# Attention network: sums inverted one head later, six decoder tiles ahead, and the experts' 32 bytes of padding out

## What was changed

In the encoder the sums of a head go to a layout of 128 partitions x 1024 (`by_side`), are inverted in eight pieces during the next head, and VectorE multiplies the features with them as it takes them out of PSUM. GpSimd's divisions and its copies of the last head's inverses are gone. One part of the MLP (`lower`) moves to `xn`, six decoder tiles are made ahead instead of four, the decoder's near tiles use eight half buffers instead of four, and GpSimd makes the first eight of them between the first and the second four additions. An exponential on two values is put behind the square root. In the experts' phase, the unused buffer `half_line` (8 x 4 bytes on each partition) is taken out.

```diff
@@ -778,7 +778,6 @@
         b1_sb, b2_sb = k.b1_sb, k.b2_sb
-        sb("half_line", [P, 8])
         w1_hi, w1_lo = sb("w1_hi", [P, KC, F], F32R), sb("w1_lo", [P, KC, F], F32R)
@@ -1397,8 +1396,8 @@
     QN = N // CH
-    PIECES = 16
-    IC = N // PIECES
+    PIECES = 8
+    IC = N // 2 // PIECES
     TAIL = 4
@@ -1414,13 +1413,20 @@
-        lower, upper = g.edge[:, 4:6, :], g.edge[:, 6:8, :]
-        last_inv = k.xn
+        upper = g.edge[:, RING - 2:RING, :]
+        lower = lambda q, c: k.xn[:, 4 * q:4 * q + 4, c * P:(c + 1) * P]
+        EARLY = RING - 2
+        inv = g.inv[:].rearrange("p c (a t) -> p (c a) t", a=2)
+        NEAR_D = 2 * NEAR
+        near_d_of = g.near[:].rearrange("p n (s d) -> p (n s) d", s=2)
+        by_side = lambda t: t.rearrange("p (i s t) -> p i s t", s=2, t=HC)
+        by_chunk = lambda t: t.rearrange("p (i t) -> p i t", t=HC)
...
@@ -1455,7 +1461,7 @@
                     if j == 0 and h >= 2:
-                        pe.wait_ge(features_free, h - 1)
+                        pe.wait_ge(features_free, 2 * (h - 1))
                     pe.wait_ge(near_e, h * NT + j + 1)
@@ -1493,7 +1499,7 @@
                 for j in range(NT):
-                    if h == 0 and j == 11:
+                    if h == 0 and j == 12:
                         back(1)
@@ -1509,7 +1515,7 @@
                         half = slice(i % 2 * DH, i % 2 * DH + DH)
-                        ins = t.matmul(ps[half, h % 2, i * CH:(i + 1) * CH], g.near[:, j % NEAR, 0:DH], edge[:, i * CH:(i + 1) * CH],
+                        ins = t.matmul(ps[half, h % 2, i * CH:(i + 1) * CH], near_d_of[:, j % NEAR_D, :], edge[:, i * CH:(i + 1) * CH],
                                        start=(j == 0), stop=(j == NT - 1))
@@ -1531,12 +1537,10 @@
             def tanh_dec(n):
-                if n < 4:
+                if n < EARLY:
                     act.wait_ge(free_e, H * NT - RING + n + 1)
-                elif n < 6:
-                    act.wait_ge(elu_ready, len(pieces))
-                elif n < 8:
-                    act.wait_ge(emb_ready, len(pieces))
+                elif n < RING:
+                    act.wait_ge(emb_ready, QN * (n - EARLY + 1))
                 else:
@@ -1558,7 +1562,7 @@
                 exp_of(n, tanh_e, exp_e)
-            for n in (0, 2):
+            for n in range(0, EARLY, 2):
                 tanh_dec(n)
@@ -1566,16 +1570,16 @@
                 s.activation(part(k.xnT, q, 0), part(k.xnT, q, 0), ACT.Identity, scale=scale[:, 0, 0:1], bias=shift[:, 0, 0:1]).then_inc(x_act, 1)
+            act.wait_ge(near_e, H * NT)
+            act.wait_ge(std_ready, 1)
+            s.activation(std[:, 1, :], std[:, 0, :], ACT.Exp).then_inc(exp_table, 1)
             for i in range(QN + 2):
                 mlp_out(i)
             root(2, (1, slice(0, 1)))
             for i in range(QN + 2, 2 * QN):
                 mlp_out(i)
-            tanh_dec(4)
-            tanh_dec(5)
-            exp_of(4, tanh_d, exp_d)
             root(3, (1, slice(1, 2)))
-            for n in range(6, H * C, 2):
+            for n in range(EARLY, H * C, 2):
                 tanh_dec(n)
@@ -1583,44 +1587,40 @@
             p = nc.gpsimd
-
-            def divide(rows, hp, heads):
-                pool.wait_ge(inverted, (heads - 1) * PIECES)
-                pool.wait_ge(features_free, heads)
-                p.tensor_tensor(k.xnT[rows, hp, :], k.xnT[rows, hp, :], g.inv[rows, hp, :], ALU.mult).then_inc(divided, 1)
 
             for n in range(H * NT):
                 h, j = divmod(n, NT)
                 if n >= NEAR:
                     pool.wait_ge(free_e, n - NEAR + 1)
                 p.tensor_copy(g.near[:, j % NEAR, 0:DH], k.xn[:, j, h * DH:(h + 1) * DH]).then_inc(near_e, 1)
-                if (h, j) == (3, NEAR):
-                    divide(slice(0, P), 0, 2)
-            divide(slice(0, DH), 1, 3)
-            pool.wait_ge(divided, 2)
-            for i in range(QN):
-                pool.wait_ge(last_ready, i + 1)
-                for side in range(2):
-                    cols = slice(i * CH + side * HC, i * CH + (side + 1) * HC)
-                    p.tensor_copy(g.inv[DH:2 * DH, 1, cols], last_inv[side * DH:(side + 1) * DH, i, :]).then_inc(inv_kept, 1)
-                    pool.wait_ge(inv_kept, 2 * i + side + 1)
-            for i, (q, c) in enumerate(pieces):
+
+            def add_x(i):
+                q, c = pieces[i]
                 pool.wait_ge(elu_ready, i + 1)
+                if i == 0:
+                    pool.wait_ge(x_act, QN)
                 p.tensor_tensor(part(upper, q, c), part(upper, q, c), part(k.xnT, q, c), ALU.add).then_inc(sum_ready, 1)
-                if i == QN - 1:
-                    pool.wait_ge(x_act, QN)
-            for n in range(H * NT):
+
+            def near_dec(n):
                 h, j = divmod(n, NT)
                 pool.wait_ge(back_sb, QN * (h // 2) + j // 4 + 1)
-                if n < NEAR:
-                    pool.wait_ge(free_e, H * NT - NEAR + n + 1)
-                else:
-                    hh, jj = divmod(n - NEAR, NT)
+                if n >= NEAR_D:
+                    hh, jj = divmod(n - NEAR_D, NT)
                     if jj in KEPT:
                         pool.wait_ge(kept_free, kept_of(hh, jj) + 1)
                     else:
                         pool.wait_ge(free_d, made_of(hh, jj) + 1)
-                p.tensor_copy(g.near[:, j % NEAR, 0:DH], k.xn[:, j, h * DH:(h + 1) * DH]).then_inc(near_d, 1)
+                p.tensor_copy(near_d_of[:, j % NEAR_D, :], k.xn[:, j, h * DH:(h + 1) * DH]).then_inc(near_d, 1)
+
+            for i in range(QN):
+                add_x(i)
+            pool.wait_ge(free_e, H * NT)
+            for n in range(NEAR_D):
+                near_dec(n)
+            for i in range(QN, 2 * QN):
+                add_x(i)
+            for n in range(NEAR_D, H * NT):
+                near_dec(n)
 
@@ -1647,16 +1647,23 @@
             def sums_out(h):
+
                 dve.wait_ge(free_e, (h + 1) * NT)
-                chain.did(v.tensor_scalar(g.inv[h % 2 * DH:(h % 2 + 1) * DH, h // 2, :], ps[DH:2 * DH, h % 2, :], 1e-30, None, ALU.max))
+                for side in range(2):
+                    chain.did(v.tensor_scalar(by_chunk(inv[side * DH:(side + 1) * DH, h, :]), by_side(ps[DH:2 * DH, h % 2, :])[:, :, side, :],
+                                              1e-30, None, ALU.max))
+                chain.settle()
+
+            def invert(h, piece):
+                cols = slice(piece * IC, (piece + 1) * IC)
+                v.reciprocal(inv[:, h, cols], inv[:, h, cols]).then_inc(inverted, 1)
 
             def features_out(h):
-                v.tensor_copy(k.xnT[h % 2 * DH:(h % 2 + 1) * DH, h // 2, :], ps[0:DH, h % 2, :]).then_inc(features_free, 1)
-                chain.settle()
-
-            def invert(rows, hp, piece):
-                cols = slice(piece * IC, (piece + 1) * IC)
-                v.reciprocal(g.inv[rows, hp, cols], g.inv[rows, hp, cols]).then_inc(inverted, 1)
+                dve.wait_ge(inverted, (h + 1) * PIECES)
+                for side in range(2):
+                    ins = v.tensor_tensor(by_side(k.xnT[h % 2 * DH:(h % 2 + 1) * DH, h // 2, :])[:, :, side, :],
+                                          by_side(ps[0:DH, h % 2, :])[:, :, side, :], by_chunk(inv[side * DH:(side + 1) * DH, h, :]), ALU.mult)
+                    ins.then_inc(features_free, 1)
 
...
@@ -1715,8 +1721,7 @@
             def back_out(c):
-                dve.wait_ge(inv_kept, 2 * QN)
-                dve.wait_ge(near_e, H * NT)
+                dve.wait_ge(elu_ready, QN * (c + 1))
                 for a in range(QN):
@@ -1725,10 +1730,11 @@
                 rows, hp = slice(h % 2 * DH, (h % 2 + 1) * DH), h // 2
-                chunks = lambda t, odd: t.rearrange("p (a b t) -> p a b t", b=2, t=CH)[:, :, odd, :]
+                at = lambda t, odd, side: t.rearrange("p (a b s t) -> p a b s t", b=2, s=2, t=HC)[:, :, odd, side, :]
                 for odd in range(2):
-                    ins = v.tensor_tensor(chunks(k.xnT[rows, hp, :], odd), chunks(ps[odd * DH:(odd + 1) * DH, h % 2, :], odd),
-                                          chunks(g.inv[rows, hp, :], odd), ALU.mult)
+                    for side in range(2):
+                        ins = v.tensor_tensor(at(k.xnT[rows, hp, :], odd, side), at(ps[odd * DH:(odd + 1) * DH, h % 2, :], odd, side),
+                                              inv[side * DH:(side + 1) * DH, h, :].rearrange("p (a b t) -> p a b t", b=2, t=HC)[:, :, odd, :], ALU.mult)
                 ins.then_inc(copied, 1)
@@ -1736,14 +1742,12 @@
                         sums_out(h - 1)
-                    if h and j == 3:
+                    if h and 3 <= j < 3 + PIECES:
+                        invert(h - 1, j - 3)
+                    if h and j == 3 + PIECES:
                         features_out(h - 1)
-                    if h >= 2 and j >= 4:
```

(55 more changed lines are left out.)

## What the kernel has to compute

```python
def _L1_gnn_ref(X, local_pattern, long_range_pattern, W, V, ...):
    Xh = X.reshape(n, H, D).transpose(1, 0, 2)
    Xw = jnp.einsum('hnd,hde->hne', Xh, W)
    f1 = jnp.einsum('hnd,hd->hn', Xw, V[:, 0, :, 0])
    f2 = jnp.einsum('hnd,hd->hn', Xw, V[:, 1, :, 0])
    sig = jax.nn.sigmoid(f1[:, :, None] + f2[:, None, :])
...
    att = ALPHA * long_att + (1.0 - ALPHA) * local_att   # both patterns are adj: one masked softmax
    Xa = jnp.einsum('hij,hjd->hid', att, Xw)             # encoder
    Xc = Xa.transpose(1, 0, 2).reshape(n, F)
    Xn = _batchnorm(Xc, enc_bn_gamma, enc_bn_beta)
    emb = _mlp_block(Xn, ...)                            # batchnorm(elu(x @ Wm.T + bm) + x)
    Yh = emb.reshape(n, H, D).transpose(1, 0, 2)
    Y = jnp.einsum('hij,hjd->hid', att, Yh)              # decoder, the same att again
    Y = jnp.einsum('hnd,hed->hne', Y, W)
...
```

## Baseline

| what | before |
|---|---|
| runs, us | 1403.39, 1421.58, 1422.43 |
| profiled execution, us | 1408.48 |
| its span, us | 1406.8 |
| mean granted clock of TensorE | 0.913 |
| busy, PE / DVE / ACT / POOL, us | 1167.0 / 1039.2 / 874.0 / 453.0 |
| ACT busy in 640 to 820 us | all of it |
| PE busy in 900 to 920 us, of 20 | 10.15 |
| PE busy in 920 to 940 us, of 20 | 20.00 |

### Profiler output for the unedited kernel

The page is one execution under the profiler, slowest core; times in us unless marked ns, Lnnn a source line. Parts: engine busy times, 40 slices in busy tenths (PEclk is TensorE's granted clock), DMA queues, the critical chain, the costliest instruction groups (busy, mean ns, idle before and its releaser), DMA issues. The chain is left out here.

```text
span 1406.8 us, 20122 instructions
## 1 busy us (share of the span) xinstructions
PE 1167.0 (83%) x7299; PEld 897.4 (64%) x7299; DVE 1039.2 (74%) x1826; ACT 874.0 (62%) x1095; POOL 453.0 (32%) x473
## 2 busy tenths in 40 slices
PE   6999996399999990859999995698983489999991
PEld 5999996299999990624343442343332289999991
DVE  7488778578888875436769898867769578888884
ACT  4566444166666652399999994599831156666661
POOL 3422210323333424003331532345522223334424
PEclk9999998689999995779999997899995689999995
DMA  6222201288888734113333332077830288887735
GB/s 157 40 46 42 49 3 48 85 303 272 274 290 269 240 99 133 75 60 149 150 144 125 150 149 90 1 269 269 300 119 21 90 290 277 285 277 264 244 130 187
DMA packets 116498, 227.19 MB, mean 161 GB/s; under 512 B 15128, under 2 KB 88496, under 8 KB 107952
## 3 DMA queue, kind: packets, MB, share of 16 engines
q1 hardware_dynamic: 105872, 196.26, 40.4%
q0 software_dynamic: 9792, 28.85, 7.9%
q10 hardware_dynamic: 736, 0.80, 0.2%
HBM read 182.03 MB, written 52.23 MB: 167 GB/s over the span
## 5 line engine op out<-in xcount | busy, mean ns | idle before, releaser
L974 ACT ACTIVATE hid_m<-ps_xn_m,b_sb 128x256 f32<-128x256 f32 (+1 forms) x384 | 144.0, 435 | 151.8 <-PE ps_xn_m L1237 103.2
L1521 ACT ACTIVATE edge<-f,f_half 128x2048 f32<-128x2048 f32 x96 | 186.1, 1987 | 14.5 <-DVE edge L1704 12.3
L1235 PE MATMUL ps_y_m<-w_hi_m,hid_hi_m 128*128 128x256 f32 x624 | 181.4, 291 | 0.5
L1165 POOL DMA_INDIRECT results<-res_m,row_of x78 | 79.7, 1021 | 301.0 <-DVE res_m L1116 291.9
L1236 PE MATMUL ps_y_m<-w_lo_m,hid_hi_m 128*128 128x256 f32 x624 | 176.3, 283 | 0.0
L1237 PE MATMUL ps_y_m<-w_hi_m,hid_lo_m 128*128 128x256 f32 x624 | 176.2, 282 | 0.0
L1526 ACT ACTIVATE edge<-edge 128x4096 f32<-128x4096 f32 x48 | 173.0, 3606 | 0.5
L950 ACT ACTIVATE w_hi_m<-xnT 128x1024 fp32r<-128x1024 f32 x96 | 101.8, 1060 | 61.0 <-DMA xnT<-in_L_ffn_W 24.4
L1452 PE MATMUL ps_att<-x,near 128*128 128x512 f32 x256 | 120.3, 609 | 21.8 <-DVE x L1642 20.1
L1237 PE MATMUL ps_xn_m<-rows_hi_m,w_lo_m 128*128 128x256 f32 x480 | 135.9, 283 | 0.0
L1235 PE MATMUL ps_xn_m<-rows_hi_m,w_hi_m 128*128 128x256 f32 x480 | 135.8, 283 | 0.0
(11 more groups left out here) (312 smaller groups left out, 2853.5 us busy)
## 6 DMA issues: line engine op xcount, KB each, us to landing
kept_dram<-x SPq DMA_DIRECT2D x32, 1024.0 KB, 3.9
x<-kept_dram SPq DMA_DIRECT2D x32, 1024.0 KB, 4.8
xn<-in_L_ffn_w SPq DMA_DIRECT2D x24, 1024.0 KB, 5.7
xnT<-in_L_ffn_w SPq DMA_DIRECT2D x24, 1024.0 KB, 7.3
xn<-in_L_ffn_W SPq DMA_DIRECT2D x24, 1024.0 KB, 5.5
xnT<-in_L_ffn_W SPq DMA_DIRECT2D x24, 1024.0 KB, 6.8
adj_b<-in_adj POOLq DMA_DIRECT2D x16, 512.0 KB, 5.1
got_m<-results SPq DMA_DIRECT2D x16, 512.0 KB, 8.5
```

Of the source, the lines that this page charges most:

```text
L974: s.activation(hid[:, m, 0:cols], ps_h[:, m, 0:cols], ACT.Relu, bias=b1_sb[:, b % 2, m:m + 1]).then_inc(hid_full, 1)
L1165: pool.indirect_dma_start(out=k.results, out_offset=bass.IndirectOffsetOnAxis(ap=k.row_of[:, t:t + 1], axis=0), in_=res[:, b % 2, s, :], i ...
L1235: nc.tensor.matmul(out, w_hi, x_hi, start=start, stop=False)
L1521: s.activation(g.edge[:, n % RING, :], g.f1[:, h, :], ACT.Tanh, scale=0.5, bias=g.f2_half[:, j, h:h + 1]).then_inc(done, 1)
```

## Measured

The edit saved 1.7% of the run time.

| | before | after |
|---|---|---|
| median, us | 1419.09 (10 runs, 1400.66 to 1423.34) | 1385.56 (10 runs, 1383.07 to 1390.40) |
| profiled execution, us | 1408.48 | 1383.33 |
| its span, us | 1406.8 | 1381.5 |
| mean granted clock of TensorE | 0.913 | 0.922 |

The ratio is 0.983, with an interval of 0.978 to 0.988. The medians alone stand 33.5 us apart. That is more than the 25 us between the two profiled executions, because the kernel before has two groups of times: of its 44 timed runs in this study (a single disturbed one of 2462.9 us is left out), 24 took 1413 to 1424 us and the other 20 took 1401 to 1410 us. The changed kernel has one group, 7 us wide.

A forecast was written before the change was run, and what follows sets the result against it. ScalarE was taken to bound the encoder, and TensorE the decoder with ScalarE as second limit. Gains of 7 + 10 + 1.3, about 18 us, took the profiled 1408.5 to 1390 us, placed at 1396 as median; range 1380 to 1409.

The forecast's parts named there:

- The encoder's end: Second graph network's encoder, last head: with the inversion spread out, the last masks end sooner, everything behind about 7 us earlier.
- TensorE's start in the decoder: Second graph network's decoder: with GpSimd's first near copies pulled ahead of the additions, TensorE starts some 10 us sooner.
- The table load: Second graph network: moving the exponential's table load off the path gives 1.3 us.
- ScalarE as a second limit: Decoder: ScalarE's pairs at 7.44 us, against some 7 us for four TensorE tiles, end near 1005, last tiles by 1012.
- The padding: Experts' buffers: removing it only moves addresses by 32 bytes; counted as 0, a few us either way.
- the last step: Whole kernel: from 1390 us for the profiled execution to a 1396 us median, the median before being 13 us above its profile.

## Afterwards

### Why the prediction was right, and where it fell short

The forecast was 1396 us, with 1380 to 1409 us as its range; the measured median is 1385.6 us. The main cause is the one that was named: GpSimd's first copies for the decoder stood behind eight additions and held TensorE back. With these copies moved ahead in the kernel before, and nothing else, the median fell from 1418.4 to 1398.8 us; with them put back in the changed kernel, it rose from 1385.6 to 1397.1 us.

- **The encoder's end, forecast at 7 us.** Up to the square root of the first norm, 7.1 us were gained, but that this is so near the forecast is in part luck. The last mask came 5.5 us sooner behind ScalarE's last exponential (6.0 instead of 11.5 us), not 7; the other 1.6 us came behind it, in the last head's four chunks (20.8 to 19.2 us from the last mask's end to the square root), which the forecast had at nothing. The reason holds: with each inversion cut into two of 64 partitions, so that VectorE has 8 more of them in a head, the last mask came 5.9 us later and the time rose by 5.3 us.
- **TensorE's start in the decoder, forecast at 10 us.** The gap of TensorE ahead of the decoder's first matmul shrank from 11.0 to 0.8 us, by 10.2 us. Another 1.5 us came from the back-projection just ahead (5.30 to 3.81 us), which the forecast had left out. That they belong to the change is not shown: in two further executions of the kernel before it took 6.64 and 3.81 us. It goes with the granted clock, which was 0.57 of full speed between 893 and 897 us in the first profile, and 1.00 in the changed kernel and in the other execution with 3.81 us.
- **The table load, forecast at 1.3 us.** The MLP, from its first matmul to the back-projection, fell by 1.6 us (19.4 to 17.8 us). But 1.1 of them come from something else: in the kernel before, GpSimd's fifth addition ran beside a tiny multiplication of VectorE, which took 1.23 us instead of 0.16, and in the changed kernel this addition stands behind the near copies. With the copies late in the changed kernel the multiplication took 1.20 us again, and with them early in the kernel before 0.16. That leaves about 0.5 us for the table load, which no run tested alone.
- **ScalarE as a second limit.** The forecast set ScalarE's 7.44 us for a pair of tiles against "some 7 us" for four tiles of TensorE. But 121.6 us for 64 tiles are 7.6 us for four, so ScalarE is no limit by its rate. TensorE ended the decoder at its own pace: 121.0 us against 121.6. ScalarE's last exponential ended 7.2 us ahead of the start of TensorE's last tile, and making only four tiles ahead cost 0.8 us in the decoder's end. The feature in the change's name gives almost nothing.
- **The padding, forecast at 0.** Put back in the changed kernel it gave 1387.5 us, against 1385.6; taken out of the kernel before, a ratio of 1.000.

These terms come to 18 us in the forecast and to 21.0 us in the traces (7.1 + 11.7 + 1.6, and 0.6 in the decoder). With 4.3 us outside the attention stage, the forecast's 1390 us for the profiled execution became 1383.3.

**Where it fell short.** The median is 10.4 us under the forecast. About 7 us of that are in the profiled execution, as just said. The rest is in the last step. The median before stood 13 us above the profiled execution, and the forecast carried about half of that over to the changed kernel (1390 became 1396, with 1409 as the upper end); the measured difference is 2.2 us. The 13 us were no noise. The kernel before has two groups of times, 1401 to 1410 us and 1413 to 1424 us, and in the two executions of the upper group that were profiled its decoder took 136.5 and 135.8 us instead of 121.6. A near copy of GpSimd was held for 11.26 us beside five VectorE masks in a row, TensorE waited 5.93 us for it, and then ran at a lower clock; the like happened twice in both. The changed kernel's longest copy in the decoder takes 2.3 us, and all its runs lie between 1383 and 1390 us. About 17 us of the 33.5 us between the medians are thus the lower group getting faster (the mean of its four runs beside the changed kernel's, 1402.2 us, to 1385.6), and the other 17 us are the end of the upper group. To end it, the early copies are enough: with them alone all six runs of the kernel before lay between 1394 and 1401 us. They may not be needed for it: with the copies late again in the changed kernel, four runs took 1393 to 1403 us, and in the profile of the slowest no copy of the decoder took over 2.32 us. Three runs of the kernel before, of which two reached 1421 to 1422 us and one 1403 us, were there to be read before the forecast: a spread of 19 us in one kernel was itself a cost with a cause.

On this waiting, the Trainium skill, "SBUF — State Buffer", section "Who interferes with whom", says that a VectorE instruction with two SBUF inputs contends with a GpSimd instruction that reads SBUF, and that the port pair which they share is an exclusive lock. The trace agrees, as the masks have two inputs in SBUF: beside a row of masks many copies end only with the mask, after up to 2.3 us instead of 0.24. It also shows more than one mask's wait: the copy of 11.26 us was held through all five of a gapless row (11.08 us).

What stays open is what makes a copy wait for the whole row instead of one mask, and which of the stages outside the attention gave the other 4.3 us between the two profiled spans. The same code reached the score projection anywhere from 586.4 to 592.1 us in these profiles, and took 372.9 to 375.8 us behind the decoder, so no cause needs to be sought in the change.

### What to carry to other kernels

Ask of every in-order queue what stands ahead of the first instruction that the next stage needs: GpSimd copies of 0.24 us, queued behind eight additions, held TensorE for 11 us. When a kernel's own times fall into two groups, profile both before the change is priced, as one group may hold a wait that the change removes. And where small GpSimd copies feed TensorE beside a row of VectorE's two-input instructions without a gap, look for the longest copy and not at the mean: here most waited for one instruction at most, but in each profiled execution of the slower group two waited for five.

### What was not expected of the hardware

A GpSimd copy of 0.24 us took 11.26 us beside five VectorE multiplications of 2.28 us each that followed one another without a gap; in another execution one was let go in a gap of 0.47 us. Yet beside other gapless rows, one of eight multiplications among them, every copy got through after 2.32 us at most. The lock works the other way too: a VectorE multiplication of one value on each partition took 1.23 us instead of 0.16 beside a GpSimd addition of 1.27 us. After that wait of 5.93 us TensorE needed 3.68 and 2.94 us for what takes 1.92 us, so by these rows a wait of 6 us costs nearly 9 us (5.93 + 1.76 + 1.02). Ahead of the decoder it was the same: after 11.0 us of idling eight matmuls took 3.68 us, after 0.8 us they took 1.94. 3.68 us is near the time at half the full clock, 1.2 GHz instead of 2.4. The Trainium skill, "TensorE: Matmul & The Clock Gate", section "What's actually happening", describes these as the clock's only two levels; the matmuls' own times here agree, 0.59 us and 1.06 to 1.12 us, with a pair of 0.80 us where one changes to the other.
